# One core of a graph and mixture-of-experts kernel: two of 32 gather steps per block fetched by SyncE and ScalarE, one DMA per row

## The chip, the core and the metric

The kernel runs on one core of a Trainium2 chip. The metric is the device time of one execution in microseconds. The core has five engines with instruction streams of their own: TensorE (PE, matrix products), VectorE (DVE), ScalarE (ACT), GpSimd (POOL) and SyncE (SP). They meet through semaphores. DMAs are issued by SyncE, ScalarE and GpSimd, and 16 DMA engines move the data.

## What is computed

x is 12500 x 256, and there are 200000 edges, each with two node numbers (src and dst) and a weight. Each edge adds its weight times the transformed row of one node (`edge_col`, the argument dst) to the sum of another (`edge_row`, the argument src). Then a mixture of experts runs on the rows.

```python
def _L0_gnn_ref(x, edge_row, edge_col, edge_val, weight, b):
    h = jnp.matmul(x, weight)
    msgs = edge_val[:, None] * h[edge_col]
    out = jax.ops.segment_sum(msgs, edge_row, num_segments=N_NODES)
    return out + b
...
x = x + _L0_gnn_ref(_layernorm(x, axis=-1), src, dst, edge_weight, L0_gnn_weight, L0_gnn_b)
x = x + _L0_ffn_ref(_layernorm(x, axis=-1)[None], ...)[0]
```

In the second line `_L0_ffn_ref` is a router with the top two of eight experts, each 256 to 512 to 256 with a gelu between.

## The kernel before

The program has four stages. First the edges are counted and sorted by the 128-node tile that they add to, while TensorE makes h = layernorm(x) W, which is stored as the DRAM table `h_rows` (12545 rows of 256 floats, 1 KB each). The sorted edges land in `runs_out`. Second, the gather stage, which the change touches. Third the router, and fourth the experts.

The gather stage works on 1728 tiles of 128 edges. 32 tiles (`LOADT`) are a block, and there are 54 blocks (`LOADS`); the loops run over pairs of blocks, i over pairs and b for the block of a pair, with the first and the last pair written out and a hardware loop between (`rounds`). Per block:

- SyncE loads the records of 32 tiles into `rec_t` (`load_runs`, line 507, shown in traces as tile fold), double-buffered by b.
- ScalarE copies them into the order that TensorE needs (`order_runs`, line 1091), TensorE transposes them (`turn_runs`, line 834, at step 16 of the block before), and ScalarE copies the result out of PSUM: `rec_idx`, the 128 row numbers of each tile, and `rec_rw`, place and weight (`take_runs`, lines 1096 and 1097).
- GpSimd issues one indirect DMA per tile, which fetches 128 rows of `h_rows`, one to each partition, into one of 16 buffers of `rows` (`gather_rows`, line 640). Once in four it waits until TensorE has freed buffers (`s_sum`).
- VectorE makes the selection matrix `pick` from place and weight (line 1480, shown as lohot), TensorE multiplies it with the rows (line 851) and VectorE adds the product to the tile of `acc` that the tile belongs to (line 1489). The number of that tile is loaded into registers, 16 at a time, by `loads` (line 419), which issues a TENSOR_LOAD.

Nothing reorders work: each engine executes its instructions as they are written. SyncE has only one DMA per block in this stage, and ScalarE only three copies.

Of the kernel before, what the change touches and what calls it, by code (L numbers as in the profile page):

```python
# [25 lines left out]
I32 = mybir.dt.int32  # L26
# [3 lines left out]
ALU = mybir.AluOpType  # L30
# [3 lines left out]
P = 128  # L34
NODES, D = 12500, 256
# [30 lines left out]
LOADT = 32  # L66
# [3 lines left out]
RW = 3 * RUN  # L70
FAR = 1 << 20
PER = 16
LNT = 7
EROWS = 2 * P
NE = (2 * NODES + EXPERTS * (EROWS - 1)) // EROWS
# [37 lines left out]
def is_last(i, n):  # L113
    return isinstance(i, int) and i == n - 1
# [23 lines left out]
def gnn_moe(nc, x, src, dst, edge_weight, gw, gb, gamma, beta, wr, br, w1, b1, w2, b2, out):  # L138
# [8 lines left out]
    with ExitStack() as ctx:  # L147
# [107 lines left out]
        ramp_t = place_words[:, 0:SLOTT]  # L255
        past_t = place_words[:, SLOTT:SLOTT + SLOTT // 2].bitcast(BF16)
        tile_bin = hot_words[0:1, 0:SLOTT].bitcast(I32)
        rec_t = fold_words[0:LOADT, 0:2 * TRUNS * RW].rearrange("p (b r w c) -> p b r w c", b=2, r=TRUNS, w=3)
        rec_u = hot_words[0:LOADT, SLOTT:SLOTT + 2 * TRUNS * RW].rearrange("p (b w r c) -> p b w r c", b=2, w=3, r=TRUNS)
        pick = lohot[:, :, :].rearrange("p t n -> p (t n)").bitcast(F32)[:, 0:4 * P].rearrange("p (s n) -> p s n", s=4)  # L260


        rec_idx = fold_words[:, 2 * TRUNS * RW:2 * TRUNS * RW + 2 * LOADT].bitcast(I32).rearrange("p (b t) -> p b t", b=2)
        rec_rw = fold_words[:, 2 * TRUNS * RW + 2 * LOADT:2 * TRUNS * RW + 6 * LOADT].rearrange("p (b w t) -> p b w t", b=2, w=2)

# [129 lines left out]
        s_row = [sem(f"s_row{k}") for k in range(PER)]  # L395
# [11 lines left out]
        s_numbers = sem("s_numbers")  # L407
        s_cleared, s_out = sem("s_cleared"), sem("s_out")

        s_held = {n: sem(f"s_held_{n}") for n in ("pe", "pool", "act", "dve")}  # L410
# [20 lines left out]
        def _(sp):  # L431
# [72 lines left out]
            def load_runs(d, b, wait):  # L504
                if wait:
                    sp.wait_ge(s_order, d - 1)
                sp.dma_start(rec_t[:, b].rearrange("t r w c -> t (r w c)"),
                             run_grid[bass.ds(d * LOADT, LOADT), :]).then_inc(s_recin[b], 16)

            def run_loads(i):  # L510
                for b in range(2):
                    load_runs(2 * i + b, b, not is_first(i))

            rounds(sp, LOADS // 2, run_loads)


# [58 lines left out]
        def _(pool):  # L575
# [107 lines left out]
        def _(pe):  # L683
# [156 lines left out]
            def sum_tiles(i):  # L840
                for b in range(2):
                    d = 2 * i + b
                    for k in range(LOADT):
                        n = LOADT * d + k
                        if k == PER // 2 and not (is_last(i, LOADS // 2) and b):
                            turn_runs(d + 1, 1 - b)
                        pe.wait_ge(s_pick, n + 1)
                        pe.wait_ge(s_row[k % PER], 16 * (2 * d + k // PER + 1))
                        if not (is_first(i) and b == 0 and k < 4):
                            pe.wait_ge(s_acc, n - 3)  # L850
                        mm(bank[k % 4][:, 0:D], pick[:, k % 4, :], rows[:, k % PER, :],  # L851
                           start=True, stop=True).then_inc(s_sum, 1)

            rounds(pe, LOADS // 2, sum_tiles)
# [89 lines left out]
        def _(act):  # L944
# [161 lines left out]
            order_runs(0, 0)  # L1106
            rounds(act, LOADS // 2, run_loads)

            def std_x1_of(n):
# [86 lines left out]
        def _(dve):  # L1196
# [277 lines left out]
            def make_pick(i, b, k):  # L1474
                n = LOADT * (2 * i + b) + k
                if k == 0:
                    dve.wait_ge(s_recd, 2 * (2 * i + b) + 2)
                if not (is_first(i) and b == 0 and k < 4):
                    dve.wait_ge(s_sum, n - 3)
                v.tensor_scalar(pick[:, k % 4, :], ramp[:, :], rec_rw[:, b, 0, k:k + 1],  # L1480
                                rec_rw[:, b, 1, k:k + 1], ALU.is_equal, ALU.mult).then_inc(s_pick, 1)

            def add_sum(i, b, k, where):
                n = LOADT * (2 * i + b) + k
# [6 lines left out]
            def sum_tiles(i):  # L1491
                for b in range(2):
                    for k in range(LOADT):
                        if k % PER == 0:
                            make_pick(i, b, k)
                            make_pick(i, b, k + 1)
                            where = loads(dve, tile_bin[0:1, bass.ds(LOADT * (2 * i + b) + k, PER)], NT - 1)
                        if (k + 2) % PER > 1:
                            make_pick(i, b, k + 2)
                        add_sum(i, b, k, where[k % PER])  # L1500

            rounds(dve, LOADS // 2, sum_tiles)

# [254 lines left out]
```

## Time and profile before

| | |
|---|---|
| median of 3 runs | 4579.8 us (4577.08 to 4580.61) |
| the profiled execution | 4577.96 us |
| its span, first to last instruction | 4576.2 us |
| mean granted TensorE clock | 0.733 |
| busy: PE, DVE, POOL, ACT | 3189.1, 2884.7, 2853.7, 843.4 us |
| first gather, last gather start | 1249.8, 3428.9 us |

The page gives, per engine, the time in which it was busy, and for each group of instructions the mean duration, the idle time ahead of it on its engine and what ended that idle time. "Issue" means that nothing the profile shows was waited for. Instructions of the queues (issue of DMAs, register loads and register arithmetic) do not count as busy; they have rows of their own, marked SPq or ACTq.

### The profile page before, as it was taken

To read this page: it belongs to the slowest core of one execution; us is meant where nothing else is said; L and a number is where in the kernel's file an instruction comes from. 1 tells how busy PE (TensorE), PEld (TensorE's weight loads), DVE (VectorE), ACT (ScalarE), POOL (GpSimd) and SP (SyncE) were. 2 spreads that over 40 slices of the span, in tenths; PEclk is the share of its full clock that TensorE was granted. 3 is DMA by queue.
4 is the path that set the end of the run, shared out by engine and by line. 5 is a ranking of instruction groups with operands and counts; after the bars stand their busy time and mean duration, and the time that the engine had idled before them with its cause. 6 is when DMAs were issued, how large, how long until landed. Compare 5 with 4: busy or idle time off the path is not lost. (4 is left out here: it accounts for less than half of the span.)

```text
span 4576.2 us, 63425 instructions
## 1 busy us (share of the span) xinstructions
PE 3189.1 (70%) x15672; PEld 2002.8 (44%) x15673; DVE 2884.7 (63%) x6734; ACT 843.4 (18%) x1739; POOL 2853.7 (62%) x2606
## 2 busy tenths in 40 slices
PE   1566666667477878777877777777774447888884
PEld 0344444445333333333333333333333436777773
DVE  1978888888555555555555555555547865665663
ACT  0023333333100000000000000000005643333331
POOL 0016666776777777777777777777763774444442
PEclk9867788888767666666666667676655559999997
DMA  0022211011033333333333333333386334444446
GB/s 25 1 70 69 95 53 31 22 35 33 22 106 106 106 106 106 106 106 106 106 106 106 106 106 106 106 106 107 104 80 205 135 108 77 76 75 80 75 75 151
DMA packets 222516, 400.36 MB, mean 87 GB/s; under 512 B 53843, under 2 KB 155014, under 8 KB 220030
## 3 DMA queue, kind: packets, MB, share of 16 engines
q0 software_dynamic: 137216, 282.92, 25.7%
q1 hardware_dynamic: 77694, 100.02, 7.1%
q10 hardware_dynamic: 7552, 16.78, 1.0%
q8 instruction: 24, 0.39, 0.0%
q14 instruction: 30, 0.25, 0.0%
HBM read 303.88 MB, written 108.73 MB: 90 GB/s over the span
## 5 line engine op out<-in xcount | busy, mean ns | idle before, releaser
L851 PE MATMUL psum<-rows,lohot 128*128 128x256 f32 x3456 | 1671.0, 601 | 513.0 <-issue 265.0
L640 POOL DMA_INDIRECT rows<-h_rows,fold x1728 | 1636.3, 947 | 551.4 <-issue 475.0
L851 PEld LDWEIGHTS psum<-rows,lohot 128*128 128x128 f32 x3456 | 787.1, 274 | 1372.7 <-DVE lohot L1480 795.4
L1489 DVE TENSOR_TENSOR acc<-acc,psum 128x256 f32 x1728 | 728.1, 421 | 922.2 <-PE psum L851 912.2
L616 POOL DMA_INDIRECT runs_out<-rec_out,addr x448 | 644.4, 1438 | 589.9 <-issue 580.0
L1480 DVE TENSOR_SCALAR lohot<-ramp,fold 128x128 f32<-128x128 f32 x1728 | 612.6, 360 | 66.5 <-issue 61.4
L675 POOL DMA_INDIRECT sums<-rows,node_st x212 | 339.0, 1599 | 410.8 <-DMA sums<-rows,node_st 336.6
L749 PE MATMUL psum<-lovals,rows 128*128 128x192 bf16 x3136 | 345.8, 263 | 107.6 <-DVE lovals L1404 107.6
L1096 ACT CAST fold<-psum 128x32 int32<-128x32 f32 x54 | 10.1, 186 | 2074.0 <-PE psum L834 1956.7
L895 PE MATMUL psum<-acc,late 128*128 x2544 | 306.2, 283 | 97.8 <-DVE late L1715 97.8
L749 PEld LDWEIGHTS psum<-lovals,rows 128*128 128x128 bf16 x3136 | 291.7, 105 | 174.5 <-DVE lovals L1404 127.2
L895 PEld LDWEIGHTS psum<-acc,late 128*128 128x128 f16 x2544 | 253.5, 101 | 144.7 <-issue 106.5
L655 POOL DMA_INDIRECT expert_in<-rows,slot_st x196 | 227.0, 1158 | 125.4 <-issue 62.9
L895 PE MATMUL psum<-late,acc 128*128 128x256 f16 x2544 | 288.5, 274 | 0.1
L1387 DVE TENSOR_TENSOR rows<-steps,hi 128x3584 bf16<-128x3584 bf16 x112 | 226.6, 2023 | 96.8 <-PE psum L749 94.8
L954 ACT CAST place<-psum 128x392 uint16<-128x392 f32 x392 | 187.5, 486 | 536.0 <-PE psum L732 533.4
L895 PEld LDWEIGHTS psum<-late,acc 128*128 x2544 | 249.9, 98 | 30.2 <-issue 0.4
L1184 ACT ACTIVATE rows<-psum,b1T 128x256 f32<-128x256 f32 x424 | 178.0, 471 | 447.4 <-PE psum L895 447.4
L1723 DVE SCALAR_TENSOR_TENSOR rows<-psum,acc 128x512 f32<-128x512 f32 x106 | 73.3, 692 | 247.7 <-DMA sums<-rows,node_st 188.0
L1223 DVE TENSOR_TENSOR hot<-numbers,bins 128x5488 bf16<-128x5488 bf16 x42 | 126.6, 3015 | 98.6 <-PE psum L696 85.2
L728 PE MATMUL psum<-base,pick_row 32*128 32x392 bf16 x112 | 36.6, 469 | 213.1 <-DVE pick_row L1338 213.1
L1404 DVE TENSOR_TENSOR lovals<-lohot,vals 128x2688 bf16<-128x2688 bf16 x112 | 173.8, 1551 | 0.0
(236 smaller groups left out, 2864.3 us busy)
## 6 DMA issues: line engine op xcount, KB each, us to landing
rows<-h_rows,fold POOLq DMA_INDIRECT x1728, 2.7
late<-expert_in SPq DMA_DIRECT2D x106, 260.0 KB, 3.3
sums<-acc SPq DMA_DIRECT2D x7, 1792.0 KB, 15.5
out_dram<-sums SPq DMA_DIRECT2D x4, 3125.0 KB, 26.3
acc<-in_x_dram SPq DMA_DIRECT2D x13, 896.0 KB
h_rows<-late SPq DMA_DIRECT2D x42, 256.0 KB, 2.2
acc<-in_L_ffn_W_dram ACTq DMA_DIRECT2D x16, 512.0 KB, 8.7
weight_pairs<-acc ACTq DMA_DIRECT2D x8, 1024.0 KB, 5.2
```

The source lines that it names most:

```text
L616: pool.indirect_dma_start(out=runs_out[:, :], out_offset=bass.IndirectOffsetOnAxis(ap=addr[:, b, h * RPH + r:h * RPH + r + 1], axis=0), in ...
L640: pool.indirect_dma_start(out=rows[:, slot_k, :], out_offset=None, in_=h_rows[:, :], in_offset=bass.IndirectOffsetOnAxis(ap=rec_idx[:, b, ...
L655: pool.indirect_dma_start(out=expert_in[:, :], out_offset=bass.IndirectOffsetOnAxis(ap=slot_st[0:n, b, c, k:k + 1], axis=0), in_=row_words ...
L675: pool.indirect_dma_start(out=sums[:, :], out_offset=bass.IndirectOffsetOnAxis(ap=node_st[:, sub, h:h + 1], axis=0), in_=ex_y[:, sub, h, : ...
L749: last = mm(grid[b][:, h].rearrange("p w n -> p (w n)"), hihot[:, piece, k % PTILES, h * P:(h + 1) * P], lovals[:, piece, k % PTILES].rear ...
L851: mm(bank[k % 4][:, 0:D], pick[:, k % 4, :], rows[:, k % PER, :], start=True, stop=True).then_inc(s_sum, 1)
L895: ins = mm(dst_ap, left[a], right[b], start=first and n == 0, stop=last_one and n == 2, skip_group_check=True)
L954: a.copy(place[:, g], counts(g % 2)).then_inc(s_evac, 1)
L1184: last = a.activation(ex_h[:, sub, c * EROWS:(c + 1) * EROWS], bank[4 * sub + 1 + half][:, c % 2 * EROWS:(c % 2 + 1) * EROWS], ACT.Gelu, b ...
L1387: v.tensor_tensor(hot_ap, steps16[:, 0:2 * n].rearrange("p (n c) -> p n c", c=2).unsqueeze(1) .broadcast_to([P, hot_ap.shape[1], n, 2]), v ...
L1480: v.tensor_scalar(pick[:, k % 4, :], ramp[:, :], rec_rw[:, b, 0, k:k + 1], rec_rw[:, b, 1, k:k + 1], ALU.is_equal, ALU.mult).then_inc(s_pi ...
L1489: v.tensor_tensor(at, at, bank[k % 4][:, 0:D], ALU.add).then_inc(s_acc, 1)
```

## The change

The first two tiles of each block (`ALONE = 2`) are no longer gathered by GpSimd. Tile 0's 128 rows are fetched by SyncE and tile 1's by ScalarE, into `single`, a double buffer in the memory of place. Each row has a DMA of its own. The row numbers are copied by ScalarE as integers into `alone`, two partitions of 128 words per block, and each engine loads them into registers, 16 at a time. GpSimd's loop runs over 30 tiles, with a ring of 15 buffers, and waits once in three. TensorE and VectorE take the thirty tiles first and the two single tiles as steps 30 and 31. `order_runs` of a block now waits until the single rows of the block two before have landed, since it overwrites their numbers.

```diff
+ALONE = 2
+RING = 15
...
+        single = place_words[:, 0:2 * ALONE * D].rearrange("p (b s d) -> p b s d", b=2, s=ALONE)
...
             def run_loads(i):
                 for b in range(2):
-                    load_runs(2 * i + b, b, not is_first(i))
-
+                    d = 2 * i + b
+                    if not (is_last(i, LOADS // 2) and b):
+                        load_runs(d + 1, 1 - b, not (is_first(i) and b == 0))
+                    held(sp, "sp", s_alone, d + 1)
+                    if not (is_first(i)):
+                        held(sp, "sp", s_sum, LOADT * (d - 1))
+                    for at in range(0, P, PER):
+                        named = loads(sp, alone[0:1, b, at:at + PER], NT * P)
+                        for r in range(PER):
+                            sp.dma_start(single[at + r:at + r + 1, b, 0, :], h_rows[bass.ds(named[r], 1), :])\
+                                .then_inc(s_single_sp[b], 16)
...
-                    for k in range(LOADT):
-                        slot_k = k % PER
-                        if k % 4 == 0 and not (is_first(i) and b == 0 and k < PER):
-
-                            held(pool, "pool", s_sum, LOADT * d + k - PER + 4)
+                    for k in range(ALONE, LOADT):
+                        m = (LOADT - ALONE) * b + k - ALONE
+                        slot_k = m % RING
+                        if m % 3 == 0 and not (is_first(i) and m < RING):
+                            before = m - RING + 2
+                            over = before // (LOADT - ALONE)
+                            held(pool, "pool", s_sum, LOADT * (2 * i + over) + before - over * (LOADT - ALONE) + 1)
...
-                        pe.wait_ge(s_row[k % PER], 16 * (2 * d + k // PER + 1))
+                        if k < LOADT - ALONE:
+                            m = (LOADT - ALONE) * b + k
+                            pe.wait_ge(s_row[m % RING], 16 * (2 * (LOADT - ALONE) // RING * i + m // RING + 1))
+                            source = rows[:, m % RING, :]
+                        else:
+                            own = k - (LOADT - ALONE)
+                            pe.wait_ge((s_single_sp, s_single_act)[own][b], 16 * P * (i + 1))
+                            source = single[:, b, own, :]
...
+                if not is_first(i):
+                    for s in (s_single_sp, s_single_act):
+                        held(act, "act", s[b], 16 * P * i)
+                held(act, "act", s_order, 2 * i + b + 1)
+                a.copy(alone[:, b, :], rec_u[0:ALONE, b, 0].rearrange("p r c -> p (r c)")).then_inc(s_alone, 1)
...
+            def single_rows(i, b, low, high):
+
+                if low == 0:
+                    held(act, "act", s_alone, 2 * i + b + 1)
+                    if not is_first(i):
+                        held(act, "act", s_sum, LOADT * (2 * i + b - 1))
+                for at in range(low, high, PER):
+                    named = loads(act, alone[1:2, b, at:at + PER], NT * P)
+                    for r in range(PER):
+                        act.dma_start(single[at + r:at + r + 1, b, 1, :], h_rows[bass.ds(named[r], 1), :])\
+                            .then_inc(s_single_act[b], 16)
+
             def run_loads(i):
-                take_runs(i, 0)
                 order_runs(i, 1)
+                single_rows(i, 0, 0, P // 2)
                 take_runs(i, 1)
+                single_rows(i, 0, P // 2, P)
                 if not is_last(i, LOADS // 2):
                     order_runs(i + 1, 0)
+                single_rows(i, 1, 0, P // 2)
+                if not is_last(i, LOADS // 2):
+                    take_runs(i + 1, 0)
+                single_rows(i, 1, P // 2, P)
```

SyncE's stream before, the two loads of records of one turn of the loop over pairs of blocks (fold is `rec_t`):

```order
L104 UNCONDITIONAL_BRANCH
L104 ISA
L507 ISA
L507 DMA fold<-runs_out 32x384
L507 ISA
L507 DMA fold<-runs_out 32x384
L104 REGISTER_ALU
L104 COMPARE_AND_BRANCH
```

The same stream now, at the start of a block's rows (place is where `alone` and `single` lie, ISA is register work for the address):

```order
L513 DMA fold<-runs_out 32x384
L425 TENSOR_LOAD place
L527 ISA
L527 DMA place<-h_rows 1x256
L527 ISA
L527 DMA place<-h_rows 1x256
```

The last two rows stand 128 times in a block, with a TENSOR_LOAD ahead of each 16. Between two loads of records SyncE now has 264 rows instead of one.

ScalarE's stream before, from one block to the next (hot is `rec_u`, the fold tiles are `rec_idx` and `rec_rw`):

```order
L1091 COPY hot<-fold 32x384
L1096 CAST fold<-psum 128x32
L1097 COPY fold<-psum 128x64
L1091 COPY hot<-fold 32x384
L1096 CAST fold<-psum 128x32
L1097 COPY fold<-psum 128x64
```

The same stream now, in the first pair; after each TENSOR_LOAD come 16 pairs of ISA and DMA, of which the first is printed:

```order
L1118 COPY hot<-fold 32x384
L1123 CAST place<-hot 2x128
L425 TENSOR_LOAD place
L1140 ISA
L1140 DMA place<-h_rows 1x256
...
L1128 CAST fold<-psum 128x32
L1129 COPY fold<-psum 128x64
...
L1118 COPY hot<-fold 32x384
L1123 CAST place<-hot 2x128
```

The copies of a block now stand among 128 one-row DMAs: two ahead of them, two in their middle.

## Rows read from the trace of the kernel before

**Rows 1.** The page, busy time, share of the span and instructions of each engine.
```profile
PE 3189.1 (70%) x15672; PEld 2002.8 (44%) x15673; DVE 2884.7 (63%) x6734; ACT 843.4 (18%) x1739; POOL 2853.7 (62%) x2606
```

**Rows 2.** Stages: length, busy of PE, PEld, DVE, ACT, POOL, clock, DMA share, GB/s.
```profile
1400.00:1800.00 400.00, 312.52 (x670) 150.20 (x669) 225.39 (x639) 6.93 (x30) 302.49 (x321) 0.65 0.37 106
...
2600.00:3000.00 400.00, 304.14 (x670) 145.53 (x669) 224.81 (x642) 6.92 (x30) 302.50 (x321) 0.68 0.37 106
```

**Rows 3.** Timeline of POOL in mid-stage: start, duration (us), instruction, idle time before.
```profile
2300.25 0.94 POOL L640 DMA_INDIRECT rows<-h_rows,fold  x1 [0.30 <-issue]
2301.50 0.95 POOL L640 DMA_INDIRECT rows<-h_rows,fold  x1 [0.30 <-issue]
```

**Rows 4.** Line 640: durations (ns), first and last start; idle time before, times.
```profile
L640 POOL DMA_INDIRECT rows<-h_rows,fold x1728: 941/947/1068, 1249.8 to 3428.9; - x192
...
  issue: 475.0, 1554
  PE psum L851: 68.7, 173
```

**Rows 5.** The page's group of the matmul, and line 1489 as in rows 4.
```profile
L851 PE MATMUL psum<-rows,lohot 128*128 128x256 f32 x3456 | 1671.0, 601 | 513.0 <-issue 265.0
...
L1489 DVE TENSOR_TENSOR acc<-acc,psum x1728: 408/422/423, 1254.0 to 3450.4; 128x256 f32 x192
```

**Rows 6.** Line 507, the load of records: issue (ns) and time to landing.
```profile
L507 SPq DMA_DIRECT2D fold<-runs_out x54: 315/316/430, 1242.6 to 3227.8; - x54
...
DMA to landing us min/median/max: 1.6/2.0/2.9
```

**Rows 7.** Line 538, eight register-addressed stores of 260 KB.
```profile
L538 SPq FUSED_REGOPS  x8: 37/37/42, 3761.3 to 3766.3; - x8
...
L538 SPq DMA_DIRECT2D expert_in<-empty x8: 332/437/931, 3761.4 to 3766.4; - x8
```

**Rows 8.** Timeline of SP: the first two of these together, and the second alone.
```profile
3761.45 0.88 SPq L538 DMA_DIRECT2D expert_in<-empty  x2
...
3761.98 0.34 SPq L538 DMA_DIRECT2D expert_in<-empty  x1
```

**Rows 9.** ScalarE's register-addressed stores: line 1006, and two of them in the timeline.
```profile
L1006 ACTq DMA_DIRECT2D weight_pairs<-acc x8: 360/377/455, 399.7 to 613.7; - x8
...
399.74 0.91 ACTq L1006 DMA_DIRECT2D weight_pairs<-acc  x2
```

**Rows 10.** Timeline of SP: DMAs with fixed addresses.
```profile
12.82 7.56 SPq L439 DMA_DIRECT2D acc<-in_src_dram  x1
20.43 0.24 SPq L446 DMA_DIRECT2D acc<-in_src_dram  x1
...
254.36 0.30 SPq L474 DMA_DIRECT2D h_rows<-acc  x1
254.70 0.34 SPq L475 DMA_DIRECT2D expert_in<-empty  x1
```

**Rows 11.** Line 550, the experts' loads with two rows per partition.
```profile
L550 SPq DMA_DIRECT2D late<-expert_in x106: 372/373/419, 3784.2 to 4492.0; - x106
```

**Rows 12.** Line 419, register loads: 16 values, one, two, two and eight (by the code).
```profile
L419 DVEq TENSOR_LOAD <-hot x108: 1096/1099/1352, 1249.0 to 3424.6; - x108
L419 SPq TENSOR_LOAD <-lovals x106: 271/277/539, 3783.7 to 4491.4; - x106
...
L419 DVEq TENSOR_LOAD <-lovals x53: 524/529/553, 3788.2 to 4510.0; - x53
...
L419 ACTq TENSOR_LOAD <-lovals x53: 483/493/732, 3789.3 to 4499.6; - x53
L419 SPq TENSOR_LOAD <-taken_i x1: 742/742/742, 3760.5 to 3760.5; - x1
```

**Rows 13.** Timeline of ACT in mid-stage, one block's first and last copy.
```profile
2305.33 0.19 ACT L1096 CAST fold<-psum 128x32 int32<-128x32 f32 x1 [38.38 <-PE psum L834]
...
2305.52 0.51 ACT L1091 COPY hot<-fold 32x384 f32<-32x384 f32 x1
```

More of the change, by code:

```diff
@@ L72 @@
 PER = 16
+ALONE = 2
+RING = 15
+assert (2 * (LOADT - ALONE)) % RING == 0
 LNT = 7
@@ L260, in gnn_moe @@
         pick = lohot[:, :, :].rearrange("p t n -> p (t n)").bitcast(F32)[:, 0:4 * P].rearrange("p (s n) -> p s n", s=4)
+        alone = place_words[0:ALONE, 2 * ALONE * D:2 * ALONE * D + 2 * P].bitcast(I32).rearrange("p (b n) -> p b n", b=2)
         rec_idx = fold_words[:, 2 * TRUNS * RW:2 * TRUNS * RW + 2 * LOADT].bitcast(I32).rearrange("p (b t) -> p b t", b=2)
@@ L394, in gnn_moe @@
         s_recin, s_order, s_recT, s_recd = sem2("s_recin"), sem("s_order"), sem("s_recT"), sem("s_recd")
-        s_row = [sem(f"s_row{k}") for k in range(PER)]
+        s_row = [sem(f"s_row{k}") for k in range(RING)]
+        s_alone, s_single_sp, s_single_act = sem("s_alone"), sem2("s_single_sp"), sem2("s_single_act")
         s_pick, s_sum, s_acc = sem("s_pick"), sem("s_sum"), sem("s_acc")
@@ L408, in gnn_moe @@
         s_cleared, s_out = sem("s_cleared"), sem("s_out")
-        s_held = {n: sem(f"s_held_{n}") for n in ("pe", "pool", "act", "dve")}
+        s_held = {n: sem(f"s_held_{n}") for n in ("pe", "pool", "act", "dve", "sp")}
         def held(eng, which, s, value):
@@ L511, in run_loads @@
                 for b in range(2):
-                    load_runs(2 * i + b, b, not is_first(i))
+                    d = 2 * i + b
[9 more added lines that the diff above has]
+                                .then_inc(s_single_sp[b], 16)
+            sp.wait_ge(s_tbl, 8)
+            load_runs(0, 0, False)
             rounds(sp, LOADS // 2, run_loads)
@@ L847, in sum_tiles @@
                         pe.wait_ge(s_pick, n + 1)
-                        pe.wait_ge(s_row[k % PER], 16 * (2 * d + k // PER + 1))
+                        if k < LOADT - ALONE:
[6 more added lines that the diff above has]
+                            source = single[:, b, own, :]
                         if not (is_first(i) and b == 0 and k < 4):
                             pe.wait_ge(s_acc, n - 3)
-                        mm(bank[k % 4][:, 0:D], pick[:, k % 4, :], rows[:, k % PER, :],
+                        mm(bank[k % 4][:, 0:D], pick[:, k % 4, :], source,
                            start=True, stop=True).then_inc(s_sum, 1)
@@ L1097, in take_runs @@
                 a.copy(rec_rw[:, b], bank[4 + b][:, LOADT:3 * LOADT].rearrange("p (w t) -> p w t", w=2)).then_inc(s_recd, 1)
+            def single_rows(i, b, low, high):
[8 more added lines that the diff above has]
+                            .then_inc(s_single_act[b], 16)
             def run_loads(i):
-                take_runs(i, 0)
                 order_runs(i, 1)
+                single_rows(i, 0, 0, P // 2)
                 take_runs(i, 1)
+                single_rows(i, 0, P // 2, P)
                 if not is_last(i, LOADS // 2):
                     order_runs(i + 1, 0)
+                single_rows(i, 1, 0, P // 2)
+                if not is_last(i, LOADS // 2):
+                    take_runs(i + 1, 0)
+                single_rows(i, 1, P // 2, P)
             order_runs(0, 0)
+            take_runs(0, 0)
             rounds(act, LOADS // 2, run_loads)
@@ L1479, in make_pick @@
                     dve.wait_ge(s_sum, n - 3)
-                v.tensor_scalar(pick[:, k % 4, :], ramp[:, :], rec_rw[:, b, 0, k:k + 1],
-                                rec_rw[:, b, 1, k:k + 1], ALU.is_equal, ALU.mult).then_inc(s_pick, 1)
+                t = (k + ALONE) % LOADT
+                v.tensor_scalar(pick[:, k % 4, :], ramp[:, :], rec_rw[:, b, 0, t:t + 1],
+                                rec_rw[:, b, 1, t:t + 1], ALU.is_equal, ALU.mult).then_inc(s_pick, 1)
             def add_sum(i, b, k, where):
@@ L1496, in sum_tiles @@
                             make_pick(i, b, k + 1)
-                            where = loads(dve, tile_bin[0:1, bass.ds(LOADT * (2 * i + b) + k, PER)], NT - 1)
+                        if k in (0, PER - ALONE):
+                            at = LOADT * (2 * i + b) + k + ALONE
+                            where = loads(dve, tile_bin[0:1, bass.ds(at, PER - ALONE if k == 0 else PER)], NT - 1)
+                            first_k = k
+                        elif k == LOADT - ALONE:
+                            where = loads(dve, tile_bin[0:1, bass.ds(LOADT * (2 * i + b), ALONE)], NT - 1)
+                            first_k = k
                         if (k + 2) % PER > 1:
                             make_pick(i, b, k + 2)
-                        add_sum(i, b, k, where[k % PER])
+                        add_sum(i, b, k, where[k - first_k])
             rounds(dve, LOADS // 2, sum_tiles)
```

## The prediction

> **What bounds the kernel now.** I read the busy shares first, then the stage table, then the rows of one engine, then the issue cost of single DMAs. The page gives no engine more than 70% of the span [rows 1], so no whole-kernel bound can be read there. The change touches one stage only, that of the gathers and sums. The stage table shows it is uniform: in each 400 us GpSimd starts 320 gathers and TensorE is granted 0.65 to 0.68 of its clock, which is a mixture of its two levels, 2.4 and 1.2 GHz [rows 2]. The timeline shows what sets that rate: a gather is 0.95 us of GpSimd followed by 0.30 us of "issue", start to start 1.25 us, and it goes on like this without a gap [rows 3]. The first gather starts at 1249.8 us, the last at 3428.9, and the last sum at 3450.4 [rows 4, 5]. Of the 1728 idle stretches ahead of a gather 1554 end by "issue" and only 173, for 68.7 us in all, by TensorE freeing a buffer [rows 4]. TensorE waits on the issue of its own queue and on VectorE, VectorE on TensorE, each with gaps in every step [rows 5]. So GpSimd is the bound: 32 steps x 1.25 = 40.0 us per block, 54 blocks = 2160 us of the stage's 2200.
>
> **What is removed.** Two gathers per block, 108 in all. If GpSimd stays the bound, a block takes 30 x 1.25 = 37.5 us and the stage loses 108 x 1.25 = 135 us. TensorE could follow: its 1671 us of matmul over 1728 steps [rows 5] are 0.97 us per step against 37.5/32 = 1.17. The ring of 15 in place of 16 buffers is covered by the same slack.
>
> **What is added.** Per block 128 one-row DMAs on SyncE and 128 on ScalarE, each with an address from a register, and per engine 8 loads of 16 registers each. The order listing shows per row one register instruction and one DMA, exactly the form of lines 507 and 538 before. There the trace shows register work (FUSED_REGOPS, 37 ns, and a short MOVE) and then the DMA_DIRECT2D, once per DMA [rows 6, 7]. These engines run in order, so a block costs the sum.
>
> One DMA: line 538 issues eight of them back to back. The first two cover 0.88 us; the second starts 0.53 after the first and takes 0.34, the shortest of the eight 0.33 [rows 7, 8]. So register work and gaps before a DMA are 0.53 less 0.33 to 0.35, 0.18 to 0.20 us; I take 0.18. On ScalarE two register-addressed stores, the median one 0.377 and the shortest 0.360, cover 0.91 us together, so 0.17 [rows 9]. For the DMA instruction itself no row shows a one-row load with a register address. The nearest: a one-row store of 1 KB took 0.30 [rows 10]; a fixed load of 127 rows took 0.24, the shortest DMA issue I found [rows 10]; the 32-row load of this same stage with a register took 0.316 [rows 6]; the two-row-per-partition load with a register 0.373 [rows 11]. A register does not lengthen it: 0.33 to 0.35 at line 538 against 0.34 for the fixed store of line 475 [rows 7, 8, 10]. I take 0.27 on SyncE, between the one-row store and the shortest load, and 0.295 on ScalarE, whose 128-row stores (0.36 to 0.377) are some 0.025 above SyncE's [rows 7, 9]. That is 0.27 + 0.18 = 0.45 us per row on SyncE and 0.295 + 0.17 = 0.465 on ScalarE. Below nothing is excluded, since an instruction can't give time back. Bounds: 0.245 + 0.17 = 0.415 and 0.373 + 0.18 = 0.555.
>
> Register loads: eight values on SyncE took 0.742, sixteen on VectorE 1.099, two on ScalarE 0.493 and on VectorE 0.529 [rows 12]. ScalarE being a little below VectorE for the same size, I take 1.07 and 0.03 of gap: 8 x 1.1 = 8.8 us per block. The Trainium skill (DMA: Bandwidth & Descriptors, Latency and other measured facts) puts the floor of a tensor load at about 600 ns; by that the loads of a block would be 8 x 0.6 = 4.8 us and the total 6033. The trace disagrees at the low end (0.271 for one value [rows 12]) and shows more for sixteen.
>
> ScalarE has more to do in a block. It reorders the next block's records, which now waits until the rows of two blocks earlier have landed: that is one landing, 2.0 us at line 507 [rows 6], then its copy of 0.51, the new copy of 2 x 128 words (at least the 0.19 of the 128 x 32 cast), and the two copies of about 0.19 each behind TensorE's transposes [rows 13]: with semaphore steps 3.3 us; bounds 2.5 and 3.5. These were free before, as the engine stood idle for 38 us ahead of them [rows 13].
>
> ScalarE per block: 128 x 0.465 + 8.8 + 3.3 = 59.5 + 8.8 + 3.3 = **71.6 us**. SyncE: 128 x 0.45 + 8.8 + 0.5 = 66.9, so it waits for ScalarE's list of the next rows at times and is not the bound. Both stand far above GpSimd's 37.5.
>
> **Who waits.** The single rows of a block are double-buffered, the row lists too, and a block's two single tiles are summed as its last two steps. TensorE reaches them after about 30 x 1.2 = 36 us and then waits for ScalarE's rows. Behind that wait stand the sums, the buffers that GpSimd needs for block d + 1, and ScalarE's own next order_runs. The two waits that could lengthen ScalarE's chain are short enough: the transposes needed in the middle of its 128 rows come at TensorE's step 16, some 20 us into the block, and it asks after 35; SyncE's rows of the same parity are done 5 us earlier. So nothing overlaps away: the block time is ScalarE's. The rows themselves are light: line 439 stood 7.56 us behind a load of 127 rows that blocked the queue [rows 10], 0.06 us per row, or 256 x 0.06 = 15 us per block. What GpSimd, TensorE and VectorE do falls within the waiting, and TensorE's clock will be granted more, which buys nothing.
>
> **Sum.** The first rows can be issued at about 1250. 54 x 71.6 = 3866, then one landing of 2.7 and a last step of 3: the stage ends at 1250 + 3866 + 6 = 5122 instead of 3451, +1671. The gain of 135 is inside this, hidden. The profiled execution took 4577.96 (span 4576.2 and 1.8 around it), so 4578 + 1671 = 6249; the median of the three runs is 4579.8, 1.8 above. I say **6250 us**. With the low ends: 53.1 + 8.8 + 2.5 = 64.4 per block, +1283, 5861. With the high ends: 71.0 + 9.6 (loads of 1.2) + 3.5 = 84.1 per block, +2347, 6925.
>
> **Rivals.**
> - *Issue is small, GpSimd stays the bound.* The Trainium skill (DMA: Bandwidth & Descriptors, Issuing engines are not separate DMA queues) says issuing from several engines saves the sequencer's time of issue, which it calls usually small against the DMA itself. For one DMA the trace agrees: 0.316 issue, 2.0 to landing [rows 6]. As a mechanism here: if a row cost under (37.5 - 8.8 - 3.3)/128 = 0.20 us on ScalarE, the gathers would still end last and the time would be 4578 - 135 = 4443. No DMA in the trace is issued in 0.20, even without its register steps. Chance 0.04.
> - *Register steps overlap the issue.* If FUSED_REGOPS and MOVE of the next row ran under the DMA of this one, a row would be 0.245 + 0.045 (the gap of the fixed pair at 254.36 and 254.70 [rows 10]) = 0.29: 37.1 + 12.1 = 49.2 per block, 4578 + 54 x 49.2 + 1256 - 3451 = 5040. Line 538 speaks against it. Chance 0.06. It decides between loss and gain no more; that is the 0.20.
> - *The queue pushes back.* Later DMAs of line 538 took up to 0.931 [rows 7] since each moved 260 KB. If one-row DMAs on one queue pushed back too, or the two queues disturbed each other, say 0.65 for the instruction, a row is 0.83 and a block 118: 4578 + 54 x 118 + 1256 - 3451 = 8755. Against it: 0.06 us per row of transport. Chance 0.09, most of it nearer to 7000.
> - *Something cancels and the time stays within 0.2% (9 us, what a measurement of this kernel can tell).* Needs a row of 0.22 on ScalarE. Chance 0.01.
>
> The forecast's own case has 0.80, and the range 5860 to 6930 is its bounds. Slower by over 0.2%: 0.80 + 0.06 + 0.09 = 0.95; faster 0.04; same 0.01.
>
> **What would show it.** In the profile after: gathers x1620 and GpSimd idle by TensorE for over half the stage; DMA_DIRECT2D x6912 on each of SyncE's and ScalarE's queues at about 0.27 and 0.295 us, start to start 0.45 and 0.465; TENSOR_LOAD x432 on each at 1.07; TensorE's longest wait, some 35 us per block, ended by the DMA of a single tile; a block of 71 to 72 us; a granted clock nearer to 1 in the stage. The prediction is wrong if a row costs ScalarE 0.2 us or less, if the issue of one engine slows the other's, or if SyncE's chain is the longer.

## The result and the profile after

| | before | changed |
|---|---|---|
| median | 4578.53 us (4 runs) | 5954.67 us (4 runs, 5953.31 to 5962.47) |
| ratio | | 1.3009, 95% interval 1.2986 to 1.3031 |
| the profiled execution | 4577.96 us | 5953.57 us |
| its span | 4576.2 us | 5951.8 us |

The kernel became slower by 1376 us. All of it lies in the gather stage: the first gather again starts at 1249.8 us, and the last sum starts at 4842.0 where it was 3450.4 [rows 4, 5]. That is 1392 us more in the stage, and some 16 us less behind it, of which more is said at the end. The changed kernel's lines 660 and 1540, with durations in ns (shortest, median, longest), first and last start:

```profile
L660 POOL DMA_INDIRECT rows<-h_rows,fold x1620: 940/946/1016, 1249.8 to 4790.0; - x180
...
L1540 DVE TENSOR_TENSOR acc<-acc,psum x1728: 406/422/423, 1254.2 to 4842.0; 128x256 f32 x192
```

The page's group of the gathers: busy time, mean ns of one, idle time ahead of it and what ended most of it.

```profile
L660 POOL DMA_INDIRECT rows<-h_rows,fold x1620 | 1533.4, 947 | 2017.1 <-PE psum L878 1141.0
```

A gather costs GpSimd what it did, 0.947 us [rows 4], and there are 108 fewer. But GpSimd now stands idle for 2017 us, mostly until TensorE frees a buffer. It is no longer the bound. Next, the waits within the stage: who waited, for whom, us in total, times, longest.

```profile
ACT hot L1118 <- DMA fold<-runs_out: 1727.4, 52, 38.9
...
PE psum L878 <- issue: 1027.0, 137, 48.3
PEld psum L878 <- DMA place<-h_rows: 930.4, 25, 37.7
PE psum L878 <- DMA place<-h_rows: 916.5, 25, 37.3
```

TensorE waits some 37 us at a time for a DMA into place, that is for a single tile: 916.5/25 in the loop turns in which the profile names the DMA, and the rest of such waits stands under "issue". It does nothing for more than half of a block. The first row is the one that the prediction did not have: ScalarE's `order_runs` (line 1118) waits for the load of records into fold, which is SyncE's. (Its 1727 us are idle time of ScalarE's arithmetic. Most of that time its queue was issuing rows; the wait itself is worked out below.) What SyncE does per row, and what a register load costs on either engine:

```profile
L527 SPq FUSED_REGOPS  x6912: 37/37/43, 1249.7 to 4836.1; - x198
L527 SPq MOVE place<-h_rows x6912: 29/29/37, 1249.8 to 4836.1; - x198
L527 SPq DMA_DIRECT2D place<-h_rows x6912: 224/225/1920, 1249.8 to 4836.2; - x198
...
L1140 ACTq DMA_DIRECT2D place<-h_rows x6912: 228/229/1959, 1250.9 to 4839.3; - x198
...
L425 SPq TENSOR_LOAD <-place x432: 1130/1230/1377, 1248.4 to 4828.6; - x144
L425 ACTq TENSOR_LOAD <-place x432: 1191/1297/1483, 1249.5 to 4831.6; - x144
```

The DMA instruction itself takes 0.225 us on SyncE and 0.229 on ScalarE. The timeline, in a window that cuts two consecutive rows out of each stream, gives what lies between them:

```profile
3000.89 0.63 SPq L527 DMA_DIRECT2D place<-h_rows  x2
...
3003.15 0.61 ACTq L1140 DMA_DIRECT2D place<-h_rows  x2
```

On SyncE 0.63 - 2 x 0.225 = 0.18 us, so this row is 0.405 us; on ScalarE 0.61 - 2 x 0.229 = 0.15, so 0.38 us. Some rows take longer, and the mean over many is a little higher. With 1.26 us for a register load and its gap on SyncE and 1.34 on ScalarE, the 128 rows and seven loads of 62.29 us below give (62.29 - 7 x 1.26)/128 = 0.42 us a row, and ScalarE's 64 rows and three loads of 30.02 us give (30.02 - 3 x 1.34)/64 = 0.41. Two blocks of SyncE's stream (a record load, then the rows of a block):

```profile
3020.15 0.32 SPq L513 DMA_DIRECT2D fold<-runs_out  x1
3022.07 62.29 SPq L527 DMA_DIRECT2D place<-h_rows  x128
3087.16 0.32 SPq L513 DMA_DIRECT2D fold<-runs_out  x1
3089.08 62.29 SPq L527 DMA_DIRECT2D place<-h_rows  x128
3151.58 0.32 SPq L513 DMA_DIRECT2D fold<-runs_out  x1
```

From record load to record load 67.0 us and 64.4 us, and so on in turn through the stage: 65.7 us on average. SyncE waits for no other engine: between the record load and the first row lies one register load (1.92 us from start to start), the 128 rows with the other seven loads take 62.29, and where a block follows the end of the hardware loop another 2.8 us pass before the next record load (0.2 us where it does not). 54 x 65.7 = 3548 us, of a stage of 3592. ScalarE meanwhile:

```profile
3083.85 1.38 ACTq L1140 DMA_DIRECT2D place<-h_rows  x4
3089.05 0.51 ACT L1118 COPY hot<-fold 32x384 f32<-32x384 f32 x1 [34.62 <-DMA fold<-runs_out]
3089.67 0.30 ACT L1123 CAST place<-hot 2x128 int32<-2x128 f32 x1
3091.34 30.02 ACTq L1140 DMA_DIRECT2D place<-h_rows  x64
```

Its last row is issued at 3085.2. It then waits until 3089.05 for the records whose load SyncE issued at 3087.16, behind its own rows. (The 34.62 us in the bracket is idle time of ScalarE's arithmetic, in which its queue was issuing rows.) So ScalarE is the one that waits, but not for all of these 3.8 us: its own hardware loop ends here too, and at the same place in `e3_sp64_act128`, where it waits for no records, 2.7 us pass (from 3042.98 + 29.67 to 3075.32, shown below). About 1 us is left as a wait.

### The profile page after: what moved, and what is told of

The parts are those of the page before. It is cut to its first block and busy times, and to the rows that moved or that the text cites. A ratio compares the mean times of both kernels' runs of the same rounds, so it can differ in the third digit from the quotient of the medians.

```text
span 5951.8 us, 106538 instructions
## 1 busy us (share of the span) xinstructions
PE 2788.5 (47%) x15672; PEld 1929.6 (32%) x15673; DVE 2808.2 (47%) x6734; ACT 865.1 (15%) x1793; POOL 2752.4 (46%) x2498
## 5 line engine op out<-in xcount | busy, mean ns | idle before, releaser
L660 POOL DMA_INDIRECT rows<-h_rows,fold x1620 | 1533.4, 947 | 2017.1 <-PE psum L878 1141.0
L878 PE MATMUL psum<-rows,lohot 128*128 128x256 f32 x3240 | 1163.9, 493 | 370.9 <-DVE lohot L1531 300.2
L878 PE MATMUL psum<-place,lohot 128*128 128x256 f32 x216 | 120.2, 696 | 1924.9 <-issue 1008.3
L878 PEld LDWEIGHTS psum<-rows,lohot 128*128 128x128 f32 x3240 | 667.6, 234 | 853.0 <-DVE lohot L1531 486.6
L878 PEld LDWEIGHTS psum<-place,lohot 128*128 128x128 f32 x216 | 54.4, 311 | 1980.6 <-issue 1050.2
L1118 ACT COPY hot<-fold 32x384 f32<-32x384 f32 x54 | 27.6, 511 | 1764.8 <-DMA fold<-runs_out 1764.8
L922 PEld LDWEIGHTS psum<-late,acc 128*128 x2544 | 249.8, 98 | 30.4 <-issue 0.6
## 6 DMA issues: line engine op xcount, KB each, us to landing
sums<-acc SPq DMA_DIRECT2D x7, 1792.0 KB, 15.5
```

The source lines that it names most:

```text
L660: pool.indirect_dma_start(out=rows[:, slot_k, :], out_offset=None, in_=h_rows[:, :], in_offset=bass.IndirectOffsetOnAxis(ap=rec_idx[:, b, ...
L878: mm(bank[k % 4][:, 0:D], pick[:, k % 4, :], source, start=True, stop=True).then_inc(s_sum, 1)
L922: ins = mm(dst_ap, left[a], right[b], start=first and n == 0, stop=last_one and n == 2, skip_group_check=True)
```

## The experiments

Each is the changed kernel with one edit, where nothing else is said. A time without a ratio is a single run; the four runs of the changed kernel lie within 9 us. The line numbers in rows of an experiment can differ by a few from the changed kernel's.

**The removed part alone, and half the rows.** In `e1_no_rows` the two loops with the one-row DMAs and the waits for them are taken out:

```diff
-                    for at in range(0, P, PER):
-                        named = loads(sp, alone[0:1, b, at:at + PER], NT * P)
...
-                            pe.wait_ge((s_single_sp, s_single_act)[own][b], 16 * P * (i + 1))
```

> Left out: all one-row DMAs and their register loads; the two last steps of a block multiply whatever stands in single. GpSimd still has 30 gathers per block. This is the removed part of the change alone. Theory (GpSimd bounds the stage at 1.25 us a gather once the rows are free): 37.5 us per block, 108 x 1.25 = 135 us below before, 4444. Rival (TensorE or VectorE can't follow at 37.5/32 = 1.17 us a step): anything from 4470 to 4578.

Measured: 4449.52 us, ratio 0.9714 (0.9698 to 0.973). In `e2_both64` each engine fetches 64 rows:

```diff
-                    for at in range(0, P, PER):
+                    for at in range(0, SP_ROWS, PER):
...
+SP_ROWS, ACT_ROWS = 64, 64
```

> Left out: rows 64 to 127 of each single tile, so 64 one-row DMAs and 4 register loads per engine and block. Theory (a block costs an engine its rows one after the other: SyncE 0.41 us a row, 1.29 a register load, 3.6 besides): 26 + 5 + 3.6 = 35 us per block, below GpSimd's 37.5, so 4444 to 4470. Rival (a fixed cost per block, such as a landing or a turn of waits between the engines, and not the rows): the time falls by much less than half of the 1376, to some 5500.

Measured: 4450.96 us, ratio 0.9715 (0.9699 to 0.9731). Both theories on GpSimd hold: without the rows the kernel gains 131 us of the 135, and with 64 rows per engine the time is the same within 2 us. That the two times are so close is in part chance, as the last sums show, of `e1_no_rows` and of `e2_both64`:

```profile
L1526 DVE TENSOR_TENSOR acc<-acc,psum x1728: 406/422/423, 1254.3 to 3317.8; 128x256 f32 x192
```

```profile
L1541 DVE TENSOR_TENSOR acc<-acc,psum x1728: 406/422/423, 1255.5 to 3344.9; 128x256 f32 x192
```

In the stage the 64 rows do cost 27 us, and the part of the program behind the stage is 24 us shorter with them (1105 us for 1129, the spans being 4450.2 and 4446.8). By the starts of these sums a block in the middle of the stage takes 37.6 us in both, so there the rows are free; the last three blocks take 169 us together for 146. So up to the point at which the issue is as long as GpSimd's 37.5 us a row costs nothing but in the last blocks, and beyond that point it counts in full. In `e7_both96` each engine fetches 96:

> Left out: rows 96 to 127 of each single tile. Theory (cost per row): SyncE 39.3 + 7.8 + 3.6 = 50.7 us per block, 5953 - 54 x 15.6 = 5110. Rival (fixed cost per block): nearer to 5700.

Measured: 5116.34 us, 6 from what was expected from a cost per row. Per block and 32 rows, (5953.6 - 5116.3)/54 = 15.5 us, or 0.48 us per row with its share of a register load (0.42 + 1.26/16 = 0.50 by the rows above). So from 96 to 128 rows the time grows by what the rows cost SyncE, and not by a share of a fixed cost per block.

**Which engine.** `e3_sp64_act128` halves SyncE's rows alone, `e4_sp128_act64` ScalarE's alone, by the same edit with 64, 128 and 128, 64.

> Left out: rows 64 to 127 of SyncE's tile only. ScalarE keeps its 128. Theory that SyncE alone bounds (block 66.3 us, ScalarE waits for its record load): the block falls to what ScalarE needs, 128 x 0.403 + 8 x 1.33 + one landing 2 + copies 0.8 and steps, about 65 us, so 5880 to 5930, because the two chains are nearly tied. Rival, my prediction's step (ScalarE bounds): no change, 5953. Rival that the two queues disturb each other: clearly below 5850.

> Left out: rows 64 to 127 of ScalarE's tile only. SyncE keeps its 128. Theory that SyncE's chain bounds: no change, 5940 to 5960. Rival, my prediction's step (ScalarE bounds): the block falls to SyncE's own, with ScalarE at 35 us. Rival that the two queues disturb each other: clearly below 5850.

Measured: 5919.62 us and 5966.53 us. Halving ScalarE's rows gains nothing. The timeline of SyncE in that run is the same as in the changed kernel:

```profile
3021.85 62.25 SPq L528 DMA_DIRECT2D place<-h_rows  x128
3086.91 0.32 SPq L514 DMA_DIRECT2D fold<-runs_out  x1
3088.83 62.33 SPq L528 DMA_DIRECT2D place<-h_rows  x128
3151.37 0.32 SPq L514 DMA_DIRECT2D fold<-runs_out  x1
```

and ScalarE's arithmetic is idle ahead of the records for 2560 us in place of 1727, and now most of that is waiting. Its last row of a block is issued at 3053.7, 33 us before SyncE's next load of records at 3086.91:

```profile
ACT hot L1119 <- DMA fold<-runs_out: 2560.1, 52, 70.0
...
3039.66 14.03 ACTq L1141 DMA_DIRECT2D place<-h_rows  x32
```

Halving SyncE's rows gains 34 us, 0.6 a block, and then ScalarE's own chain shows. Its stream in that run:

```profile
3008.76 0.51 ACT L1119 COPY hot<-fold 32x384 f32<-32x384 f32 x1 [30.86 <-issue]
...
3042.98 29.67 ACTq L1141 DMA_DIRECT2D place<-h_rows  x64
3075.32 0.51 ACT L1119 COPY hot<-fold 32x384 f32<-32x384 f32 x1 [33.55 <-issue]
...
3138.91 0.51 ACT L1119 COPY hot<-fold 32x384 f32<-32x384 f32 x1 [30.92 <-issue]
```

66.6 and 63.6 us, 65.1 on average, with nothing from SyncE to wait for. So the two chains are 65.7 and 65.1 us long. SyncE's sets the time, ScalarE's would set nearly the same, and since both experiments leave the other engine's row cost as it was, the two queues do not slow each other's issue here.

**Issue or transport.** `e5_short_rows` moves 16 words per row:

```diff
-sp.dma_start(single[at + r:at + r + 1, b, 0, :], h_rows[bass.ds(named[r], 1), :])
+sp.dma_start(single[at + r:at + r + 1, b, 0, 0:16], h_rows[bass.ds(named[r], 1), 0:16])
```

and likewise on ScalarE.

> Each one-row DMA moves 16 words in place of 256; left out: the other 240 words of each single row. Same number of DMAs, registers and loads. Theory (issue bounds): no change, 5940 to 5960. Rival (transport of the rows, which all go through one engine, bounds or holds up the issue): faster, by up to 15 us per block.

Measured: 5951.34 us. The bytes cost nothing; the issue does. `e6_fixed_rows` keeps DMAs and bytes and takes the registers away:

```diff
-                        named = loads(sp, alone[0:1, b, at:at + PER], NT * P)
...
-sp.dma_start(single[at + r:at + r + 1, b, 0, :], h_rows[bass.ds(named[r], 1), :])
+sp.dma_start(single[at + r:at + r + 1, b, 0, :], h_rows[at + r:at + r + 1, :])
```

> Same number and size of one-row DMAs, but at fixed addresses (rows 0 to 127 of the table, so not the rows wanted): no register load, no register arithmetic. Theory (the sequencer's steps add up): a row is the DMA instruction and its gap, 0.225 + 0.045 = 0.27 us, 34.6 us a block, with 4 to 5 us besides 39 to 40: 4490 to 4540. Rival (the DMA queue or landing takes the 0.41 us a row whatever the register work): at least 52 + 4 us a block, above 5400.

Measured: 5314.14 us. That is 640 us faster, but 770 slower than I expected, and still below the rival's 5400. The issue did become short. ScalarE's stream, one block:

```profile
3028.28 0.30 ACT L1122 CAST place<-hot 2x128 int32<-2x128 f32 x1 [12.18 <-DMA place<-h_rows]
3028.52 19.49 ACTq L1138 DMA_DIRECT2D place<-h_rows  x64
...
3048.35 20.34 ACTq L1138 DMA_DIRECT2D place<-h_rows  x63
3069.22 0.51 ACT L1117 COPY hot<-fold 32x384 f32<-32x384 f32 x1 [20.86 <-issue]
3081.24 0.30 ACT L1122 CAST place<-hot 2x128 int32<-2x128 f32 x1 [11.51 <-DMA place<-h_rows]
```

128 rows are issued in 40.2 us, 0.31 each (the instruction took 0.274 in place of 0.229). But then the engine stands for 11.5 us until the rows have landed, and a block takes 53.0 us. So there is a second limit behind the issue: here 256 one-row DMAs land in some 53 us, 0.2 us each, though they are issued in 40. For one queue that is 53/128 = 0.41 us a row, the rival's number, if not by its mechanism, as `e10_fixed_sp_only` will show. In the changed kernel, at 65.7 us per block, this limit is hidden. Four runs look for its cause, each by an edit to `e6_fixed_rows`. In `e9_fixed_short` the rows are 16 words (the slices `0:16` as above):

> As the kernel with fixed addresses (5314, where ScalarE stood 12 us a block waiting for rows already issued), but each one-row DMA moves 16 words in place of 256. Left out: the right rows, and 240 words of each. Theory (256 one-row DMAs share one DMA engine, and moving 1 KB each there is what takes 0.2 us a row): the landings keep up, a block is the issue, 128 x 0.27 to 0.30 and 4 to 5 us, 39 to 44 us: 4490 to 4760. Rival (each DMA costs that engine 0.2 us whatever it moves): no change, 5314.

Measured: 5238.46 us, close to the rival. In `e10_fixed_sp_only` ScalarE issues none (its loop and the waits for it are out):

> As the kernel with fixed addresses, but only SyncE issues its 128 one-row DMAs of 1 KB per block, ScalarE none. Left out: the right rows, and ScalarE's tile. Theory (the two queues share one DMA engine at 0.2 us a row): 128 x 0.2 = 26 us of transport, below the 35 of issue: a block of 38 to 40 us, 4470 to 4550. Rival (each queue by itself lands its rows at 0.4 us each): 128 x 0.4 = 52 us, no change from 5314.

Measured: 4544.91 us, as the theory has it. SyncE's block, in this run, is all issue:

```profile
3000.97 37.91 SPq L526 DMA_DIRECT2D place<-h_rows  x128
3039.55 0.33 SPq L513 DMA_DIRECT2D fold<-runs_out  x1
```

In `e11_fixed_thin_gathers` GpSimd's gathers move 16 words per partition:

```diff
-out=rows[:, slot_k, :], out_offset=None, in_=h_rows[:, :],
+out=rows[:, slot_k, 0:16], out_offset=None, in_=h_rows.rearrange("t (a d) -> (t a) d", d=16)[:, :],
```

With the same row numbers the gathers now also read from a sixteenth of the table, 64 bytes apart in place of 1 KB, and a memset ahead of the stage fills the part of the buffers that they leave out.

> As the kernel with fixed addresses (5314), but GpSimd's 30 gathers per block move 16 words per partition in place of 256. Left out: the right rows, and 240 words of each gathered row. Theory (the one-row DMAs wait their turn behind the gathers' 4 KB packets on the DMA engine that they share): the landings keep up, 39 to 44 us a block, 4490 to 4760. Rival (an engine takes some 0.2 us per one-row DMA by itself, whatever else moves): no change, 5230 to 5314.

Measured: 5151.36 us, outside both. Part of the gain of 163 us lies at the end of the stage, where SyncE's last 256 rows took 144 us in `e6_fixed_rows` and take 90 here:

```profile
3985.64 144.23 SPq L526 DMA_DIRECT2D place<-h_rows  x256
```

```profile
3886.38 90.50 SPq L526 DMA_DIRECT2D place<-h_rows  x256
```

By the starts of the sums a block in the middle of the stage takes 51.2 us in place of 53.1, some 100 us over the stage, and the last three take 132 in place of 193. And in `e12_fixed_spread` the addresses are spread, on SyncE as here and on ScalarE 49 rows further:

```diff
-sp.dma_start(single[at + r:at + r + 1, b, 0, :], h_rows[at + r:at + r + 1, :])
+sp.dma_start(single[at + r:at + r + 1, b, 0, :], h_rows[97 * (at + r) + 1:97 * (at + r) + 2, :])
```

> As the kernel with fixed addresses (5314), in which both engines fetched the neighbouring rows 0 to 127 of the table, but the rows lie 97 apart (97 KB) and SyncE's and ScalarE's are different ones. Left out: the right rows. Theory (many one-row DMAs to the same small stretch of the table hold each other up, as in the stage's last blocks, where all indices are row 0): the landings keep up, 39 to 44 us a block, 4490 to 4760. Rival (an engine or a queue takes some 0.2 us per one-row DMA whatever the address): no change, 5230 to 5320.

Measured: 5316.21 us. So the limit is not the addresses of the single rows (5316 against 5314), hardly their bytes (76 us of 770), and only in small part the gathers beside them (some 100 us of 770). What remains is a cost of about 0.2 us per DMA when both queues issue one-row DMAs at once, whatever these move. The packets themselves do not fill that time. The page's table of queues, for 2600 to 3000 us of `e9_fixed_short`, has ScalarE's queue as

```profile
q10 hardware_dynamic: 1974, 0.07, 0.7%
```

which is two packets for each of its DMAs there, and 0.007 x 16 x 400 = 45 us for 987 of them, 0.05 us each. With one queue at work nothing of the limit is seen, but at 0.30 us per row one queue would not reach a limit of 0.2 us per DMA. So these runs do not settle whether one DMA engine through which all these DMAs might go takes it, or whether the two queues hold each other up on the way.

**A version that beats both.** `e8_one_tile_shared` computes everything. One tile per block is single; SyncE fetches its rows 0 to 63 and ScalarE 64 to 127. GpSimd does 31 gathers in the old ring of 16, with slot k % 16, and TensorE waits for both halves:

```diff
-ALONE = 2
+ALONE = 1
+HALF = P // 2
...
+                        if (k == ALONE or k % 4 == 0) and not (is_first(i) and b == 0 and k < PER):
+                            held(pool, "pool", s_sum, LOADT * d + k - k % 4 - PER + 3)
...
+                            pe.wait_ge(s_single_sp[b], 16 * HALF * (i + 1))
+                            pe.wait_ge(s_single_act[b], 16 * HALF * (i + 1))
+                            source = single[:, b, 0, :]
```

> The full computation with one single tile per block in place of two: 31 gathers by GpSimd in a ring of 16, and one tile whose rows 0 to 63 are fetched by SyncE and 64 to 127 by ScalarE. Theory: SyncE 35 and ScalarE 36 us per block, below GpSimd's 31 x 1.25 = 38.75, so GpSimd stays the bound and 54 x 1.25 = 67 us go: 4511. Rival (gathers and one-row DMAs disturb each other, or waits between the engines take it back): 4540 to 4700.

Measured: 4519.95 us, ratio 0.9865 (0.9848 to 0.9881) to before, a gain that is small but clear of the noise. In mid-stage the gathers follow each other at 1.25 us as before:

```profile
3002.86 0.95 POOL L656 DMA_INDIRECT rows<-h_rows,fold  x1 [0.30 <-issue]
3004.11 0.94 POOL L656 DMA_INDIRECT rows<-h_rows,fold  x1 [0.30 <-issue]
```

The last sum, by line 1537 of that kernel:

```profile
L1537 DVE TENSOR_TENSOR acc<-acc,psum x1728: 406/421/423, 1255.7 to 3411.4; 128x256 f32 x192
```

It starts at 3411.4 where it was 3450.4 [rows 5], 39 us earlier and not 67. SyncE's timeline in mid-stage and at the end of the stage shows where most of the rest went:

```profile
3007.96 30.36 SPq L526 DMA_DIRECT2D place<-h_rows  x64
3038.53 0.32 SPq L512 DMA_DIRECT2D fold<-runs_out  x1
...
3241.06 125.32 SPq L526 DMA_DIRECT2D place<-h_rows  x128
```

The last 128 rows of SyncE, two blocks of them, take 125 us, 1 us per row, where 64 take 30.4 in mid-stage. Two blocks of 38.75 would be 77.5; 48 us are lost, where GpSimd alone lost some 35 in the stage's last stretch before (worked out in the last section). By the starts of the sums, the last three blocks take 172 us together, where they took 154 before and should take 3.75 less: 21 of the 28 us that are missing. The rest is spread over the stage. These blocks are the ones in which the sorted edges are used up: by a count from the inputs, which no trace shows, about 1645 of the 1728 tiles hold edges, and the rest, two and a half blocks, have only the filled-in row number 0, so that every DMA fetches the same row.

## Why the prediction was right, and where it missed

- *GpSimd was the bound before, at 1.25 us a gather, and two gathers less are worth 135 us.* Right: 131 by `e1_no_rows`. TensorE follows at that rate.
- *The rows cost each engine their sum, and their issue takes GpSimd's place as the bound.* Right: from 96 rows (5116) to 128 the time grows by the cost of 32 rows per block, and in mid-stage 64 rows cost nothing.
- *One row.* The mechanism was right and the size too large. The steps ahead of a DMA were taken at 0.18 and 0.17 us and measured 0.18 and 0.15. The DMA instruction was taken at 0.27 and 0.295 and measured 0.225 and 0.229, below the shortest that I found in the trace of before (0.24 [rows 10]), so also below my lower bound of 0.245. ScalarE's surcharge of 0.025 wasn't there. By the means, with the rows that take longer, a row was 0.42 on SyncE, just above my low end of 0.415, and 0.41 on ScalarE, just below it. Most of the difference to the forecast is this term on ScalarE: 128 x (0.465 - 0.41) = 7 us per block. The measured 5955 lies near the low end of the range, 5861, for this reason.
- *Register loads.* Taken at 1.07, measured 1.23 on SyncE and 1.30 on ScalarE: 8 x 0.23 = 1.8 us more per block on ScalarE, the other way. The Trainium skill's floor of about 600 ns (DMA: Bandwidth & Descriptors, Latency and other measured facts) is half of what sixteen values took.
- *ScalarE's block is the longer.* **This step failed**, and a longer chain of SyncE was one of the prediction's own signs of being wrong. I had 71.6 us for ScalarE and 66.9 for SyncE, and said that SyncE would wait for ScalarE. It is the other way: SyncE's 65.7 us set the block and ScalarE waits for SyncE's record load. `e4_sp128_act64` shows it: half of ScalarE's rows gone, no gain. ScalarE's own chain is 65.1 us, overstated by the row, so the time suffered little from the swap. My number for SyncE was within 1.2 us of the measured, and had I taken that chain, 54 x 66.9 would have given 5996; but that is partly luck, since rows taken 3.8 us too long (128 x 0.03) stand against loads 1.3 us and all the rest 1.3 us too short.
- *What I left out.* The 2.8 us at the end of SyncE's hardware loop, once per two blocks, against nothing of the kind in the loop of before, whose body is short. The page's table of queues (packets, MB, share) has more of kind instruction, in the changed kernel and before:

```profile
q14 instruction: 452, 3.70, 0.2%
```

```profile
q14 instruction: 30, 0.25, 0.0%
```

  3.70 MB for 0.25 fits with the long body's instructions being fetched again in each turn. The other runs agree: `e2_both64`, with half the rows, has 2.38 MB and loses some 3 us at the end of a turn; `e6_fixed_rows`, with all 256 DMAs in a turn of SyncE but no register work between them, has 43 packets and 0.35 MB, and there only 0.7 us pass from the last row to the next record load (0.2 where the loop does not end). So the loss goes with the traffic, not with the number of DMAs; how long a body can be before it starts was not tried. And the last blocks of the stage, which are longer in both kernels (below).
- *A slip in the text:* the transposes stand at step 8 of the block, not at 16 (`PER // 2`). They are needed after half of ScalarE's rows, so they came even earlier than I said, and nothing waited for them: the copy of line 1128 follows the rows directly.
- *TensorE waits for the single tiles, about 35 us per block:* 37 us a time, but the working was off. I had it reach them after 36 us of a block of 71.6; it does so after 65.7 - 37 = 29, since up to 15 gathers can run ahead during the wait. Two errors of 6 and 7 us nearly cancel in the 35.
- *The clock would be granted nearer to 1.* Wrong. Two stretches of the stage, with columns as in [rows 2]:

```profile
2200.00:3000.00 800.00, 282.86 (x804) 161.70 (x804) 256.37 (x768) 13.59 (x50) 347.49 (x368) 0.64 0.23 66
3000.00:3800.00 800.00, 283.55 (x804) 162.94 (x804) 256.36 (x768) 13.30 (x48) 348.23 (x368) 0.64 0.23 66
```

  TensorE's busy share fell from 0.78 [rows 2] to 0.35, and the mean granted clock stayed at 0.64. It has gained in the tiles themselves, whose matmuls take 493 ns on average for 601 [rows 5], while the single tiles right behind the long wait take 696. It made no difference to the time.
- *The rival that the issue is small:* what it would have taken was a row under 0.20 us. The Trainium skill (DMA: Bandwidth & Descriptors, Issuing engines are not separate DMA queues) calls the issue usually small relative to the DMA. One row's 0.225 us is, against the 2.0 us to landing of [rows 6]; 128 of them one behind the other are not.
- *The rival that the queue pushes back:* not at this pace. But `e6_fixed_rows` shows that a limit of this kind lies close behind, at 53 us per block, which I had put at 15.

## What to carry to other kernels

A DMA is not only its flight: multiply the time that the issuing engine needs for one, with its register steps and its share of the register load (here 0.50 us), by the number per period, and compare it with the period of the engine that is to be relieved. Here 128 per engine (62 us) stood against 37.5. 64 of them fit, and with one tile relieved in place of two they gave a gain of 61 us (1.35%), 39 of them in the stage. Work out the chain of every engine that issues, since two that come out alike may swap places, and look at the queue of the engine that also loads something small for the others: what it issues last, all wait for.

## What the runs showed of the hardware that I had not expected

- A one-row DMA of 1 KB with its address from a register took 0.225 us to issue, less than any fixed or wider DMA of the kernel before that I had read (0.24 to 0.37 [rows 6], [rows 10], [rows 11]). With fixed addresses, issued faster one behind the other, the same instruction took 0.26 to 0.27 us.
- Two queues with one-row DMAs landed 256 of them in 53 us, 0.2 us each, when these moved 1 KB, and in 52 us when they moved 64 bytes (`e6_fixed_rows`, `e9_fixed_short`).
- The blocks in which all gathers fetch the same row are slow. The second of these two stretches of the kernel before is its last three blocks, with columns as in [rows 2]:

```profile
3000.00:3300.00 300.00, 234.57 (x501) 110.80 (x501) 168.36 (x480) 4.85 (x21) 226.95 (x240) 0.66 0.37 106
3300.00:3449.00 149.00, 107.69 (x190) 45.88 (x190) 64.30 (x184) 0.99 (x5) 86.28 (x91) 0.52 0.80 81
```

  The DMA engines' share doubles from 0.37 to 0.80 while the rate falls from 106 to 81 GB/s, and GpSimd starts 91 gathers in 149 us in place of 119: (119 - 91) x 1.25 = 35 us lost. In the changed kernel SyncE's last 256 rows take 163 us for the 125 of mid-stage:

```profile
4673.64 162.78 SPq L527 DMA_DIRECT2D place<-h_rows  x256
```

  The slowness needs GpSimd's gathers to move whole rows: in `e11_fixed_thin_gathers`, where they fetch 64 bytes in place of 1 KB, still all from one address, the last three blocks take 51, 52 and 29 us, where one in mid-stage takes 51. With 1 KB the blocks are slow even where the single rows come from different addresses (`e6_fixed_rows`: 76, 78 and 40 us, where one in mid-stage takes 53). So one address alone is not enough; that one address and 1 KB together are the cause is an inference, since no run spread what the empty tiles fetch.
- The part of the program behind the gather stage took 1126 us before (4576.2 less 3450.4), 1110 in the changed kernel and 1108 in `e8_one_tile_shared` (4518.9 less 3411.4), though nothing in it was edited. So of the 61 us that `e8_one_tile_shared` gains some 18 come from there. `e1_no_rows` does not have them (4446.8 less 3317.8 is 1129). All seven kernels with register-addressed single rows have the short end, 1105 to 1110 us, and all seven without them, the fixed addresses too, the long one, 1126 to 1134. Why is open.
